# Graph attention in two layers: 48 sources for each partition instead of 49, and the four rows of a quad side by side

**Profiler page.** How to read it: one execution, slowest core, us unless ns; L and a number is a source line. 1 busy time by engine, 2 the same in 40 slices (tenths; PEclk the granted TensorE clock), 3 DMA queues, 4 the chain that set the end, 5 groups by cost and what they waited for, 6 DMA issues and landing times.

```text
span 780.6 us, 11771 instructions
## 1 busy us (share of the span) xinstructions
PE 320.1 (41%) x1866; PEld 275.9 (35%) x1867; DVE 495.3 (63%) x1373; ACT 340.7 (44%) x934; POOL 413.3 (53%) x475
## 2 busy tenths in 40 slices
PE   0016123544624355344362444537125354555523
PEld 0015022533523244243352433526124353444523
DVE  4466715887877868788687887225123757666655
ACT  0011031362543434436254362454245677676754
POOL 3005626657575574655756747430167666656671
PEclk9999556656556565665665656657567766565675
DMA  9999999999999999999999722220223232333276
GB/s 269 215 222 219 221 238 234 229 231 224 236 222 214 226 225 240 239 223 239 225 237 228 183 65 60 54 58 1 80 46 70 59 88 58 86 72 85 58 69 68
DMA packets 45664, 123.28 MB, mean 158 GB/s; under 512 B 7934, under 2 KB 32686, under 8 KB 38318
## 3 DMA queue, kind: packets, MB, share of 16 engines
q0 software_dynamic: 19328, 99.46, 60.5%
q1 hardware_dynamic: 17668, 16.53, 7.6%
q10 hardware_dynamic: 8618, 6.76, 2.8%
HBM read 190.03 MB, written 9.96 MB: 256 GB/s over the span
## 4 chain that ended last, share of the span: by engine, by line
DVE 32%; DVEq 16%; issue 15%; DMA 13%; POOL 9%; PE 6%; ACT 5%; ACTq 2%; POOLq 0%; SPq 0%
DVE scan_buf L907 8%; DVEq L908 6%; DMA scan_buf<-in_adjT 4%; POOL st_rows L420 4%; DMA st_rows<-in_feat,idx_f 4%; DVE tmax L976 3%; DVE occ L910 3%; POOL st_rows L376 3%; DMA st_mask<-in_adjT,idx_m 2%; DMA st_rows<-table,idx_h 2%; DVE y L1071 2%; PE ps_S L791 2%; DVEq L232 2%; DVE stats L1077 2%; POOL st_mask L385 2%
## 5 line engine op out<-in xcount | busy, mean ns | idle before, releaser
L907 DVE TENSOR_TENSOR scan_buf<-scan_buf 128x5488 bf16<-128x5488 bf16 (+2 forms) x84 | 153.3, 1825 | 25.8 <-DMA scan_buf<-in_adjT 21.4
L420 POOL DMA_INDIRECT st_rows<-table,idx_h x128 | 129.7, 1013 | 48.3 <-issue 35.3
L376 POOL DMA_INDIRECT st_rows<-in_feat,idx_f x112 | 120.6, 1077 | 41.6 <-issue 29.9
L385 POOL DMA_INDIRECT st_mask<-in_adjT,idx_m x112 | 111.6, 996 | 41.3 <-issue 29.9
L976 DVE TENSOR_REDUCE tmax<-ps_S 110x4 f32<-110x1024 f32 x28 | 34.3, 1225 | 124.2 <-PE ps_S L792 58.9
L340 POOL DMA_DIRECT2D scan_buf<-in_adjT x56 | 31.5, 586 | 115.5 <-DVE occ L910 112.1
L770 PE MATMUL ps_O<-V,probT 128*110 x480 | 77.4, 328 | 14.3 <-ACT probT L536 14.2
L770 PEld LDWEIGHTS ps_O<-V,probT 128*110 128x110 f32 x480 | 71.4, 220 | 19.5 <-issue 19.5
L758 PE MATMUL ps_T<-ident,prob 110*128 110x110 f32 x240 | 50.7, 390 | 51.4 <-ACT prob L512 48.8
L861 PE MATMUL ps_S<-ident,scan_buf 128*110 128x128 f32 x120 | 28.4, 416 | 95.1 <-ACT scan_buf L670 95.1
L579 ACT ACTIVATE xn<-y,shifts,rstd 110x128 f32<-110x128 f32 x112 | 46.0, 481 | 43.9 <-DVE shifts L1098 37.1
(11 more groups left out here) (147 smaller groups left out, 828.3 us busy)
## 6 DMA issues: line engine op xcount, KB each, us to landing
scan_buf<-in_adjT POOLq DMA_DIRECT2D x56, 1347.5 KB, 22.3
masks<-fill ACTq DMA_DIRECT2D x16, 220.0 KB
fill<-masks SPq DMA_DIRECT2D x16, 220.0 KB, 2.4
x_all<-in_feat SPq DMA_DIRECT2D x1, 3136.0 KB, 15.1
table<-hrow SPq DMA_DIRECT2D x14, 223.4 KB
xT_sb<-in_xT SPq DMA_DIRECT2D x14, 220.0 KB, 31.5
xres<-in_x SPq DMA_DIRECT2D x14, 220.0 KB
out_x<-xn ACTq DMA_DIRECT2D x14, 220.0 KB
```

Of the source, the lines that this page charges most:

```text
L376: pool.indirect_dma_start(out=st_rows[:, 0, u, 0:D], out_offset=None, in_=feat, in_offset=bass.IndirectOffsetOnAxis(idx_f[:, u:u + 1].bitc ...
L385: pool.indirect_dma_start(out=st_mask[:, u, :], out_offset=None, in_=adjT, in_offset=bass.IndirectOffsetOnAxis(idx_m[:, u:u + 1].bitcast(U ...
L420: pool.indirect_dma_start(out=st_rows[:, 1 - h, u, :], out_offset=None, in_=table, in_offset=bass.IndirectOffsetOnAxis(idx_h[:, h, u:u + 1 ...
L907: nc.vector.tensor_tensor(units[:, :, 0:keep], units[:, :, 0:keep], units[:, :, w - keep:w], ALU.max)
```

**Old kernel.**

| | us |
|---|---|
| Median of 3 runs | 782.45 |
| Lowest and highest run | 781.22, 789.73 |
| Profiled execution, its own time | 782.23 |
| Span of its profile | 780.6 |
| Busy: PE, PEld, DVE, ACT, POOL | 320.1, 275.9, 495.3, 340.7, 413.3 |
| Mean granted TensorE clock | 0.653 of full speed |

**Reference program.**

```python
def _L0_gnn_ref(xx_anchor, input, adj, weight):
    anchor_adj = jnp.einsum('md,de,ne->mn', xx_anchor, weight, input)
    scores = jnp.where(adj > 0, anchor_adj, NEG_PAD)
    atten = jax.nn.softmax(scores / TEMPERATURE, axis=1)
    return atten @ input

def _L1_gnn_ref(input, adj, W, a):
    h = input @ W
    a1, a2 = (a[:F_, 0], a[F_:, 0])
    s1 = h @ a1
    s2 = h @ a2
    e = jax.nn.leaky_relu(s1[:, None] + s2[None, :], negative_slope=LEAKY_SLOPE)
    masked = jnp.where(adj > 0, e, jnp.float32(NEG_INF))
    attention = jax.nn.softmax(masked, axis=1)
    return attention @ h

x = _layernorm(x + _L0_gnn_ref(x, L0_gnn_input, adj, L0_gnn_weight), axis=-1)
x = _layernorm(x + _L1_gnn_ref(x, adj, L1_gnn_W, L1_gnn_a), axis=-1)
```

**Change tried.** Nodes get other numbers. Before, node number = group x 110 + row; now, within a quad, node number = row x 4 + group. The 16 padding rows, before the last 16 of group 55, are now the last four rows of each of the last four groups, which in both layouts are the numbers 6144 to 6159. The sources kept for the scan, before 49 x 128 = 6272, are now 48 x 128 = 6144, so C is 48. The rows of x, table and output of a quad are moved as 110 pieces of four rows each, where they were 440 pieces of one row. The host deals each node to the group with the least held weight, where it weighed the missing weight against the free rows. On the last quad ScalarE's two copies of turned rows take the pads from each group.

```diff
-    x_quads = x.rearrange("(q g i) d -> q i g d", g=Q, i=G)
-    out_quads = out.rearrange("(q g i) d -> q i g d", g=Q, i=G)
-    table_quads = table.rearrange("(q g i) d -> q i g d", g=Q, i=G)
-    xT_quads = xT.rearrange("d (q i) -> q d i", i=Q * G)
+    x_quads = x.rearrange("(q i g) d -> q i (g d)", g=Q, i=G)
+    out_quads = out.rearrange("(q i g) d -> q i (g d)", g=Q, i=G)
+    table_quads = table.rearrange("(q i g) d -> q i (g d)", g=Q, i=G)
+    xT_quads = xT.rearrange("d (q n) -> q d n", n=Q * G)
...
-                sp.dma_start(xres[0:G, odd, :, :], x_quads[bass.ds(q, 1), :, :, :].rearrange("q i g d -> (q i) g d")
+                sp.dma_start(xres[0:G, odd, :, :].rearrange("i g d -> i (g d)"),
+                             x_quads[bass.ds(q, 1), :, :].rearrange("q i e -> (q i) e")
                              ).then_inc(s_xrl[odd], 16)
...
-                sp.dma_start(table_quads[bass.ds(r, 1), :, :, :].rearrange("q i g d -> (q i) g d"),
-                             hrow[0:G, odd, :, :]).then_inc(s_st, 16)
+                sp.dma_start(table_quads[bass.ds(r, 1), :, :].rearrange("q i e -> (q i) e"),
+                             hrow[0:G, odd, :, :].rearrange("i g d -> i (g d)")).then_inc(s_st, 16)
...
-                    nc.scalar.copy(xnT[:, Q * G - PADS:Q * G], ps_X[:, Q * G - PADS:Q * G])
-                    nc.scalar.activation(xnT[:, 0:Q * G - PADS], ps_X[:, 0:Q * G - PADS], ACT.Copy,
+                    turned, source = (v[:, 0:Q * G].rearrange("p (g i) -> p g i", g=Q) for v in (xnT, ps_X))
+                    nc.scalar.copy(turned[:, :, G - PADS // Q:G], source[:, :, G - PADS // Q:G])
+                    nc.scalar.activation(turned[:, :, 0:G - PADS // Q], source[:, :, 0:G - PADS // Q], ACT.Copy,
                                          accum_out=xsum[:, r:r + 1]).then_inc(s_xTc, 1)
...
-                act.dma_start(out_quads[bass.ds(r, 1), :, :, :].rearrange("q i g d -> (q i) g d"), xn[0:G, odd, :, :]
-                              ).then_inc(s_out[odd], 16)
+                act.dma_start(out_quads[bass.ds(r, 1), :, :].rearrange("q i e -> (q i) e"),
+                              xn[0:G, odd, :, :].rearrange("i g d -> i (g d)")).then_inc(s_out[odd], 16)
...
-                    nc.vector.tensor_scalar(lists[:, listed(t), 0], jcol[:, :], float(N - 1), None, ALU.min)
+                    nc.vector.tensor_scalar(lists[:, listed(t), 0], jcol[:, :], float(COLS - 1), None, ALU.min)
...
-    cols = P * -(-rows // P)
+    cols = P * -(-n // P)
...
-    room[-1] -= pads
+    room[-Q:] -= pads // Q
...
-        need = np.where(taken < room, (share.sum() / NG - held) / np.maximum(room - taken, 1), -np.inf)
-        group = int(need.argmax())
+        group = int(np.where(taken < room, held, np.inf).argmin())
...
-    node = node.reshape(-1)
+    node = node.reshape(NG // Q, Q, g).transpose(0, 2, 1).reshape(-1)
...
-    columns = spread(np.ascontiguousarray(spread(adj, rows).T), cols)
+    columns = spread(np.ascontiguousarray(spread(adj, rows).T), rows)[:cols]
...
-        "xT": np.ascontiguousarray(spread(x, rows).T),
-
-        "adjT": np.concatenate([columns.reshape(cols, NG, g).transpose(1, 0, 2).reshape(-1, g),
+        "xT": np.ascontiguousarray(spread(x, rows).reshape(NG // Q, g, Q, d).transpose(3, 0, 2, 1).reshape(d, rows)),
+
+        "adjT": np.concatenate([columns.reshape(cols, NG // Q, g, Q).transpose(1, 3, 0, 2).reshape(-1, g),
                                 np.zeros((1, g), adj.dtype)]),
-        "feat": spread(np.asarray(inputs["L0_gnn_input"]), cols),
+        "feat": spread(np.asarray(inputs["L0_gnn_input"]), rows)[:cols],
```

More of the change, by code:

```diff
@@ L279, in load_turned @@
                     apart(sp)
-                sp.dma_start(xT_sb[:, odd, :], xT_quads[bass.ds(q, 1), :, :].rearrange("q d i -> (q d) i")
+                sp.dma_start(xT_sb[:, odd, :], xT_quads[bass.ds(q, 1), :, :].rearrange("q d n -> (q d) n")
                              ).then_inc(s_xTl[odd], 16)
@@ L1162 @@
     room = np.full(NG, g)
-    room[-1] -= pads
+    room[-Q:] -= pads // Q
+    held = np.zeros(NG)
     taken = np.zeros(NG, int)
-    held = np.zeros(NG)
     node = np.full((NG, g), -1)
     for at in range(n):
-        need = np.where(taken < room, (share.sum() / NG - held) / np.maximum(room - taken, 1), -np.inf)
-        group = int(need.argmax())
+        group = int(np.where(taken < room, held, np.inf).argmin())
         node[group, taken[group]] = at
```

**Forecast.** It took the first stage as bound by DMA time; 782.4 us less 8 for fewer scan bytes and 4 for fewer row packets gave 770.4, predicted as 770.5 us, between 762 and 779 us.

**Effect.** Change in run time: -1.5%.

| | before | after |
|---|---|---|
| Median, us (runs beside each other, 4 each) | 786.09 | 775.65 |
| Lowest and highest | 781.22, 790.26 | 773.75, 776.75 |
| Ratio, 95% interval | | 0.9854 [0.9815, 0.9894] |
| Span of the profile | 780.6 | 775.0 |

The changed kernel is 1.5% faster by the ratio (11.5 of 786.09 us); the two medians lie 10.4 us apart. Ratios and intervals leave out runs over 1.5% above the fastest of their kernel (none here, but 3 to 11 of the kernel before in each later set); medians and ranges take all runs. In later comparisons the kernel before ran longer still, 789 to 791 us in the median, and its runs lay between 778.95 and 798.8 us, while the changed kernel stayed between 773.8 and 777.1. So there are two things to explain: some 6 us less in the kernel's shortest kind of execution (the two spans, 780.6 and 775.0 us) and a spread that is gone.

The account below looks back on a forecast made before the run.

Parts of the forecast that it names:

- two terms: Whole kernel: 8 us from fewer scan bytes and 4 us from fewer row packets, taken off 782.4 us.
- The first stage bound by DMA time: First stage, until about 449 us: DMA time is the bound, and shortening it moves everything behind it.
- 8 us for 2% fewer scan bytes: First stage's scan loads: 1.58 MB less at 230 GB/s, 6.9 us, up to 9 us, taken as 8 us.
- DMA row of nines: First stage: 16 DMA engines busy at nine tenths or more in 23 of 40 slices, read as a DMA bound.
- neither leaves the engines idle: First stage: buffers freed by VectorE's folds and gathers queued behind scan loads were said not to idle the DMA engines.
- VectorE's folds, 4 us shorter: VectorE's folds and reductions: shrink by 1/49, 4 us in all, mostly parallel with transfers, so nothing added.
- The rows' fewer packets: Row transfers of x and table, nearly all in the full stage: 110 packets for 440 a quad, 4 us.
- A second turn in one quad: Both layers: a group over 256 sources costs its quad another turn, about 797 us; chance of slower 0.06.

**Why the time was right and the reasons were not.**

The forecast was 770.5 us from 782.4, a ratio of 0.985; measured is 0.9854, 775.65 us beside a kernel before that ran at 786.09. The total and the side are right, but it was summed from two terms that do not exist in that form; that they add up to nearly the measured gain is luck.

**The cause.** Two things made the kernel faster: less VectorE work in a stage whose pace VectorE sets (3.4 to 3.8 us), and fewer rounds stretched by transfers that land late (by subtraction the larger part, some 7 us). In the first stage the pace is set by VectorE's round through a quad, 31.95 us before and 31.53 after in a quad without disturbance. The folds in it work on 48 sources instead of 49 (3.0 + 1.6 + 0.9 + 1.6 us twice, all 1/49 shorter), and nothing hides them: when the first maximum of each fold was done twice, 82.7 us of VectorE's work with not a byte more, the kernel took 79.7 us longer. And the kernel before had disturbed quads. In its trace of a run of 788 us TensorE waited 10.75 us for one load of the turned input, which stood in SyncE's queue behind transfers of 440 small rows, and the round took 37.87 us for 31.95; a trace at 782 us has no such wait. Either part of the change by itself does away with most of the long runs. With 48 sources alone the kernel took 775.7 and 776.1 us in two comparisons, beside 789.1 and 790.8; with the side-by-side rows and the new dealing at 49 sources 780.8 beside 789.1; with both, 776.0. The two gains overlap and don't add.

**The first stage bound by DMA time, with 8 us for 2% fewer scan bytes.** This is the step of the prediction that failed. When the changed kernel loaded 49 sources and folded 48, it took 777.39 us beside 775.99: the bytes are worth at most 1.4 us, a sixth of the forecast. Only at the beginning does VectorE wait for loads: 22.5 us in all with the bytes of before, 21.1 and 20.8 in the changed kernel's two traces, and its third prefix counts start at 100.5 us for 99.2 and 98.9. By the last prefix counts even that is gone, 465.5 us for 465.5 and 464.9. I had read the DMA row of nines (22 slices, 429 us; I had counted 23) and "neither leaves the engines idle" as a bound. The row says that packets were under way, not that anything waited for them: the scan runs about three quads ahead, a load has a quad's time and more to land, and between 50 and 460 us the folds waited 4 us in all for one, before and after. Before, in VectorE's list of waits of that stretch (us in total, times, longest), and on the page for the whole span:

```profile
DVE scan_buf L907 <- DMA scan_buf<-in_adjT: 3.9, 2, 2.1
...
L907 DVE TENSOR_TENSOR scan_buf<-scan_buf 128x5488 bf16<-128x5488 bf16 (+2 forms) x84 | 153.3, 1825 | 25.8 <-DMA scan_buf<-in_adjT 21.4
...
L340 POOL DMA_DIRECT2D scan_buf<-in_adjT x56 | 31.5, 586 | 115.5 <-DVE occ L910 112.1
```

**VectorE's folds, 4 us shorter, put at nothing because they run in parallel with the transfers.** This failed with it. With the new rows in place and the same 49 sources loaded, folding 48 of them instead of 49 took the time from 780.77 to 777.39 us, 3.4 us, and in the traces of the two the last prefix counts start at 465.5 us instead of 469.3. The folds' own work in the changed kernel is 3.7 us less (maxima 150.4 us for 153.3, reductions 43.5 for 44.3), so they count at full length. The lines above would have told it before the change: no wait for the scan's loads beyond 3.9 us in the steady part, and GpSimd idle for 112 us before it issued them, until folds ended.

**The rows' fewer packets, put at 4 us of DMA engine time.** This term was undersized and had the wrong path. The packets' time shrank by more than forecast, from 7.6% of 780.6 us to 6.7% of 775.0 on 16 engines, 118 us or 7.4 us for each engine, which is 12.8 ns for each of 9,240 packets fewer where 5 to 10 were put in. But engine time isn't where it counts. With every packet as before and only the turned input's load issued ahead of the table's store, the kernel took 780.7 us beside 790.8, a ratio of 0.9919 where the side-by-side rows with the new dealing brought 0.9909 at 49 sources. What counts is when the load lands. The exchange takes it out from behind the small rows and also issues it 10 to 14 us earlier; the side-by-side rows leave it behind the store and make it land sooner. The Trainium skill, DMA: Bandwidth & Descriptors, section "Queues, rings and completion order", says that each engine takes turns between the queues it has work for, and that within one ring descriptors are consumed in order. The traces agree with it: the turned input is one load of 220 KB and takes 31.5 us in the median to land behind 440 small rows, 19.8 us behind 110 large ones.

**A second turn in one quad, named as the strongest way to a slower kernel.** It didn't occur: the maximum of the scores runs 28 times, 14 in each layer, before and after. The new dealing by itself gave a ratio of 1.0016 [0.998, 1.0052].

**What stays open.** At 48 sources with the small row packets the median is that of the changed kernel, though three of twelve runs were over 779 us. Its two traces have as many long issues of the turned input's load as those of before, and in one the load took 32.8 us to land in the median while the run took 774.6 us; so why 48 sources alone end most of the long runs isn't known. With only the new dealing, one trace had a quad of 36.99 us whose last wait was for gathered masks (6.36 us) and not for the turned input; what the small packets do to the gathers was not measured by itself. Only two traces with a quad over 36 us were taken, so how much of the long runs each of the two waits makes is open too. The second layer took 1 to 3 us longer in the changed kernel's traces (190.1 and 190.6 us from the first to the last matmul of `ident` and `scan_buf`, for 187.8 and 189.0 before) and gives some of the gain back; it was 189.7 us with the new dealing alone, and no run tells whether that is more than the scatter of traces.

**What to carry to other kernels.**

A row of nines for the DMA engines isn't by itself a bound: look for who waits for their data, and for how long, in the stage itself; if the loads wait for buffers and nobody waits for the loads, price the engine that frees the buffers at the full length of its work. Ask of each small transfer what stands ahead of it in its queue, and put the load that gates the next step ahead of a store of many small rows: that exchange of two lines was worth 0.8% by the ratio here, 10 us between the medians. When the runs of one kernel spread by 2% and those of its variant by 0.4%, take a trace of a long run and compare it quad by quad with a short one: here the 6 us between two traces were in two quads.

**What the runs showed of the hardware that I had not expected.**

An issue of a DMA on SyncE's own queue is not always short. The turned input's load took 0.3 to 1.5 us to issue in most quads, but 6 to 19 us in two to four of them in each of six traces, each time behind a transfer of 440 rows of 512 or 520 bytes; behind 110 rows of four times the size it took 0.35 to 2.0 us in five traces, but for a pair of loads at 82 us that the traces show as one entry of 32 to 41 us in every kernel.

VectorE's bf16 maximum of 128x5376 takes 2.955 us. The Trainium skill, VectorE: DVE Perf Modes, gives `tensor_tensor` on bf16 in SBUF twice the rate of fp32 in its section "The perf-mode tier table (the rule you actually need)", and for fp32, where N elements take N cycles, a duration of (N+151)/0.96 ns in its section "The TRN2 errata — SBUF-src ops pay a fixed extra latency per instruction". An estimate that carries this over to bf16 with half the elements is (5376/2 + 151)/0.96 = 2957 ns, and the trace agrees.

The first stage's DMA row reads nine tenths or more in 22 slices both in the changed kernel at 775 us and with 2% more scan bytes at 777; with 83 us more work on VectorE sevens and eights appear in its first half.
